# The second mixture of experts in three shares, with the later shares placed between the expert tiles

### Which function is being tuned?

```python
    def _L1_ffn_ref(x, ln_gamma, ln_beta, router_w, gate_up_w, down_w):
        ...
        logits = jnp.clip(xf @ router_w.T, -CLAMP, CLAMP)
        m = jnp.max(logits, axis=-1, keepdims=True)
        e = jnp.exp(logits - m)
        probs = e / (jnp.sum(e, axis=-1, keepdims=True) + ROUTER_EPS)
        probs = jnp.clip(probs, ROUTER_EPS, 1.0)
        topk_p, topk_i = jax.lax.top_k(probs, TOP_K)
        dense_gate = jnp.zeros((N, N_EXPERTS), probs.dtype).at[jnp.arange(N)[:, None], topk_i].add(topk_p)
        out = jnp.zeros_like(xf)
        for eid in range(N_EXPERTS):
            xe = xf * dense_gate[:, eid:eid + 1]
            gu = xe @ gate_up_w[eid].T
            gate, up = jnp.split(gu, 2, axis=-1)
            hidden = jax.nn.silu(gate) * up
            out = out + hidden @ down_w[eid].T
        return x + out.reshape(B, S, D)
    ...
    x = x + _layernorm(_L1_ffn_ref(_layernorm(x, axis=-1), ...), axis=-1)
```

### Which lines change?

The second mixture has three shares (3, 3 and 2 batches, 12, 12 and 8 tiles, with 32, 32 and 24 slots). Only the first is placed before the experts. The placing of the others is cut into steps (a generator that yields after each), and VectorE does some steps behind its work of every tile slot: four in a slot from slot 1 on for share 1, three from slot 22 on for share 2. ScalarE scales the rows of the second choice two to a slot, from slots 12 and 37 on, and TensorE counts the ranks behind slots 7 and 30. The ranks of the later shares take the second bank of the tile transposes, so that the transposes of this mixture have one bank, and each waits for the copy of the one before.

```diff
-SHARES = (Shares(4, 4), Shares(3, 5))
+SHARES = (Shares(4, 4), Shares(3, 3, 2))
...
@@ route_slot_vector
                     v.wait_ge(sg("lg_out"), BATCH + b + 1)
-                    place1(v, h)
+                    place1_keys(v, h)
+                    if h == 0:
+                        at_once(place1(v, 0))
@@ route_slot_scalar
-                h = places_at(1, s - 1, ROUTE_LAG)
-                if h is not None:
-                    second_rows(h)
+                if places_at(1, s - 1, ROUTE_LAG) == 0:
+                    at_once(second_rows(0))
...
             if s == BATCH + 1:
-                h = places_at(1, BATCH, ROUTE_LAG)
-                if h is not None:
-                    second_rows(h)
                 share(SHARES[1].n - 1)
-                second_rows(SHARES[1].n - 1)
@@ route_tensor
-                h = places_at(1, s, ROUTE_LAG)
-                if h is not None:
-                    rank(pe, 1, h)
-            rank(pe, 1, SHARES[1].n - 1)
+                if places_at(1, s, ROUTE_LAG) == 0:
+                    rank(pe, 1, 0)
@@ choose (and so in second_choice, weights, count_rows, sorted_places, tile_experts)
             vdo(v, nc.vector.tensor_reduce(m32[:, 0, tl], of(key), AX, ALU.max))
+            yield
             vdo(v, nc.vector.tensor_tensor(of(t8), of(key), wide(m32[:, 0]), ALU.is_equal))
+            yield
...
@@ ranked
-            cols = bank[:, RANK_B[n], (k * TILES + tl.start) * EXPERTS:(k * TILES + tl.stop) * EXPERTS]
+            at = XT + 1 if n == 1 and tl.start else RANK_B[n]
+            cols = bank[:, at, (k * TILES + tl.start) * EXPERTS:(k * TILES + tl.stop) * EXPERTS]
@@ experts
+        PLACE_FROM, PLACE_RATE = {1: 1, 2: 22}, {1: 4, 2: 3}
+        SECOND_FROM, RANK_AT = {1: 12, 2: 37}, {1: 7, 2: 30}
+
+        def turned_at(n, m):
+            return XT + m % 2 if n == 0 else XT
...
-                    nc.tensor.transpose(bank[:, XT + m % 2, 0:P], xr[:, m // 4 % 2, m % 4, :], ident).then_inc(sg("x_turned"), 1)
+                    if n == 1:
+                        need(pe, "xT_in", s, at0)
+                    nc.tensor.transpose(bank[:, turned_at(n, m), 0:P], xr[:, m // 4 % 2, m % 4, :], ident).then_inc(sg("x_turned"), 1)
...
+                beside(s)
...
@@ place1
-            for step in PLACING:
-                step(v, 1, h)
-                if step is second_choice:
-                    weights(v, 1, h)
+            yield from first_choice(v, 1, h)
+            yield from second_choice(v, 1, h)
+            yield from weights(v, 1, h)
+            yield from count_rows(v, 1, h)
+            yield from sorted_places(v, 1, h)
             for b in SHARES[1].batches(h):
                 for t in range(b * TPB, (b + 1) * TPB):
                     i = nc.vector.tensor_scalar(xe[0][:, t, :], rows1[:, t, :], gain[:, 0, t:t + 1], None, ALU.mult)
-                i.then_inc(sg("xe0_ready"), 1)
+                    if t == (b + 1) * TPB - 1:
+                        i.then_inc(sg("xe0_ready"), 1)
+                    yield
+            yield from tile_experts(v, 1, h)
+
+        def place_slot_vector(v, s):
+            for h in range(1, SHARES[1].n):
+                if s >= PLACE_FROM[h]:
+                    if h not in placing:
+                        placing[h] = place1(v, h)
+                    for _ in range(PLACE_RATE[h]):
+                        if next(placing[h], "done") == "done":
+                            break
...
-            experts_vector(v, 1)
+            experts_vector(v, 1, lambda s: place_slot_vector(v, s))
...
+            def place_slot_scalar(s):
+                for h in range(1, SHARES[1].n):
+                    if s >= SECOND_FROM[h]:
+                        if h not in turning:
+                            turning[h] = second_rows(h)
+                        for _ in range(2):
+                            if next(turning[h], "done") == "done":
+                                break
+
+            experts_scalar(act, 1, place_slot_scalar)
...
-            experts_tensor(pe, 1)
+            experts_tensor(pe, 1, lambda s: [rank(pe, 1, h) for h in range(1, SHARES[1].n) if s == RANK_AT[h]])
```

More of the change, by code:

```diff
@@ L995, in front_vector @@
                     for step in PLACING:
-                        step(v, 0, h)
+                        at_once(step(v, 0, h))
             asked_of["memory"] = (branch, fresh)
@@ L999, in front_vector @@
             for h in range(SHARES[0].n):
-                weights(v, 0, h)
+                at_once(weights(v, 0, h))
         def shared_product(v, b):
@@ L1188, in share_of, with at_once @@
             return tl, (lambda a: a[:, tl, :]), (lambda a: a[:, tl, None].broadcast_to([P, SHARES[n].tiles[h], EXPERTS]))
+        def at_once(steps):
+            for _ in steps:
+                pass
         def choose(v, dst, n, h):
@@ L1193, in choose @@
             vdo(v, nc.vector.tensor_reduce(m32[:, 0, tl], of(key), AX, ALU.max))
+            yield
             vdo(v, nc.vector.tensor_tensor(of(t8), of(key), wide(m32[:, 0]), ALU.is_equal))
+            yield
             vdo(v, nc.vector.tensor_tensor(of(t8), of(t8), par("rank8")[:, None, :].broadcast_to([P, tl.stop - tl.start, EXPERTS]),
                                            ALU.mult))
+            yield
             vdo(v, nc.vector.tensor_reduce(m32[:, 0, tl], of(t8), AX, ALU.max))
+            yield
             vdo(v, nc.vector.tensor_tensor(of(dst), of(t8), wide(m32[:, 0]), ALU.is_equal))
+            yield
         def first_choice(v, n, h):
-            choose(v, hot[0], n, h)
+            yield from choose(v, hot[0], n, h)
         def second_choice(v, n, h):
@@ L1207, in second_choice @@
             vdo(v, nc.vector.scalar_tensor_tensor(of(key), of(hot[0]), -3.0e38, of(key), ALU.mult, ALU.add))
-            choose(v, hot[1], n, h)
+            yield
+            yield from choose(v, hot[1], n, h)
             nc.vector.tensor_tensor(of(hot[2]), of(hot[0]), of(hot[1]), ALU.add).then_inc(sg("hot_ready"), 1)
+            yield
         def weights(v, n, h):
@@ L1229, in count_rows @@
                                                  ALU.mult, ALU.add)
+                if e % 4 == 3 and e < EXPERTS - 1:
+                    yield
             vdo(v, i)
+            yield
             c8 = of(t8).rearrange("p t e -> p (t e)").rearrange("p (e t) -> p e t", e=EXPERTS)
@@ L1330, in need, with experts_tensor @@
                 eng.wait_ge(sg(name), base + value)
-        def experts_tensor(pe, n):
+        def experts_tensor(pe, n, beside=lambda s: None):
             at0 = n * SLOTS
@@ L1371, in slot, with experts_scalar @@
                     i.then_inc(sg("y_done"), 1)
+                beside(s)
             tiles_on(n, slot)
-        def experts_scalar(act, n):
+        def experts_scalar(act, n, beside=lambda s: None):
             at0 = n * SLOTS
@@ L1381, in slot @@
                     need(act, "gu_done", s - 1, at0)
-                    nc.scalar.activation(xT2[:, m % 2, :], bank[:, XT + m % 2, 0:P], ACT.Identity).then_inc(sg("xT_in"), 1)
+                    nc.scalar.activation(xT2[:, m % 2, :], bank[:, turned_at(n, m), 0:P], ACT.Identity).then_inc(sg("xT_in"), 1)
                 if has(n, s, 1):
@@ L1392, in slot, with experts_vector @@
                     nc.scalar.activation(hTb[:, o, :], bank[:, HT + o, 0:MID], ACT.Identity).then_inc(sg("hT_in"), 1)
+                beside(s)
             tiles_on(n, slot)
-        def experts_vector(v, n):
+        def experts_vector(v, n, beside=lambda s: None):
             at0 = n * SLOTS
@@ L1844, in lead1, with place1_keys @@
                                     ALU.add).then_inc(sg("xa_ready"), 1)
+        def place1_keys(v, h):
+            tl, of, wide = share_of(1, h)
+            vdo(v, nc.vector.tensor_scalar(of(lg), of(lg), -10000.0, 10000.0, ALU.max, ALU.min))
+            vdo(v, nc.vector.tensor_reduce(m32[:, 0, tl], of(lg), AX, ALU.max))
+            nc.vector.tensor_tensor(of(key), of(lg), wide(m32[:, 0]), ALU.subtract).then_inc(sg("key_ready"), 1)
         def place1(v, h):
@@ L1848, in place1 @@
             m1 = lambda k: m32[:, k, tl]
-            vdo(v, nc.vector.tensor_scalar(of(lg), of(lg), -10000.0, 10000.0, ALU.max, ALU.min))
-            vdo(v, nc.vector.tensor_reduce(m1(0), of(lg), AX, ALU.max))
-            nc.vector.tensor_tensor(of(key), of(lg), wide(m32[:, 0]), ALU.subtract).then_inc(sg("key_ready"), 1)
             v.wait_ge(sg("pr_ready"), 1 + h + 1)
             vdo(v, nc.vector.tensor_reduce(m1(0), of(pr), AX, ALU.add))
+            yield
             vdo(v, nc.vector.tensor_scalar(m1(0), m1(0), 1e-8, None, ALU.add))
+            yield
             vdo(v, nc.vector.reciprocal(m1(1), m1(0)))
+            yield
             vdo(v, nc.vector.tensor_tensor(of(pr), of(pr), wide(m32[:, 1]), ALU.mult))
+            yield
             vdo(v, nc.vector.tensor_scalar(of(pr), of(pr), 1e-8, 1.0, ALU.max, ALU.min))
+            yield
```

(24 more changed lines are left out.)

### Where does the old version spend its time?

How to read it: one execution, slowest core, us unless ns; L and a number is a source line. 1 busy time by engine, 2 the same in 40 slices (tenths; PEclk the granted TensorE clock), 3 DMA queues, 4 the chain that set the end, 5 groups by cost and what they waited for, 6 DMA issues and landing times. The chain is left out here.

```text
span 1111.0 us, 15462 instructions
## 1 busy us (share of the span) xinstructions
PE 768.4 (69%) x3624; PEld 436.1 (39%) x3624; DVE 722.6 (65%) x2047; ACT 560.4 (50%) x1299; POOL 589.1 (53%) x639
## 2 busy tenths in 40 slices
PE   3682888656699999756648888888824349999600
PEld 2321555343466666422213333333313326666400
DVE  5657888694343334679569999999958463333533
ACT  1251211372255455357677777777745245455633
POOL 3102343255771171688228888888854767270174
PEclk9686555656899999977759999999965559999855
DMA  9400000000233252410000000000000024342132
GB/s 343 126 1 0 2 0 0 1 1 33 72 119 91 78 136 73 153 27 19 0 0 1 0 0 0 0 0 0 0 1 1 33 73 129 97 127 84 58 80 81
DMA packets 70894, 56.76 MB, mean 51 GB/s; under 512 B 5680, under 2 KB 66096, under 8 KB 70192
## 3 DMA queue, kind: packets, MB, share of 16 engines
q1 hardware_dynamic: 62352, 35.70, 10.9%
q0 software_dynamic: 8192, 16.79, 4.8%
q10 hardware_dynamic: 288, 3.54, 0.7%
HBM read 29.28 MB, written 26.74 MB: 50 GB/s over the span
## 5 line engine op out<-in xcount | busy, mean ns | idle before, releaser
L1290 POOL DMA_INDIRECT big<-made_rows,row_of x128 | 123.5, 965 | 174.0 <-issue 78.9
L1778 POOL TENSOR_TENSOR scratch<-scratch 128x512 f32<-128x512 f32 x128 | 160.7, 1271 | 71.3 <-ACT scratch L1748 36.1
L1405 DVE TENSOR_TENSOR scratch<-scratch,bank 128x256 f32<-128x256 f32 x160 | 67.2, 421 | 171.2 <-ACT scratch L1387 167.2
L1353 PE MATMUL bank<-experts_up,scratch 128*128 x320 | 167.9, 607 | 2.9 <-ACT scratch L1382 2.9
L1275 POOL DMA_INDIRECT sorted_rows<-big,row_of x128 | 124.6, 974 | 66.5 <-issue 36.9
L1692 DVE TENSOR_TENSOR_SCAN scratch<-bank,scratch 128x512 f32<-128x512 f32 x128 | 153.0, 1211 | 0.0
L1796 PE MATMUL bank<-scratch,pk 128*128 128x512 f32 x256 | 137.6, 621 | 1.2 <-POOL scratch L1778 0.4
L207 POOL TENSOR_TENSOR rstd<-var,pow_c 128x4 f32<-128x4 f32 x72 | 78.6, 1092 | 73.0 <-DVE var L190 39.3
L1741 ACT ACTIVATE bank<-big,scratch 128x512 f32 (+1 forms) x128 | 88.4, 691 | 53.9 <-DVE scratch L1692 53.4
L1387 ACT ACTIVATE scratch<-bank 128x256 f32<-128x256 f32 x160 | 61.3, 383 | 95.7 <-PE bank L1353 95.6
L1369 PE MATMUL bank<-experts_down,scratch 128*128 x640 | 98.6, 277 | 0.1
(11 more groups left out here) (265 smaller groups left out, 1530.8 us busy)
## 6 DMA issues: line engine op xcount, KB each, us to landing
scratch<-sorted_rows SPq DMA_DIRECT2D x40, 256.0 KB
made_rows<-scratch SPq DMA_DIRECT2D x40, 256.0 KB, 2.4
sorted_rows<-zeros SPq DMA_DIRECT2D x1, 3072.0 KB, 29.3
sorted_rows<-zeros SPq DMA_DIRECT2D x1, 2560.0 KB, 21.3
experts_up<-up ACTq DMA_DIRECT2D x1, 2304.0 KB, 10.2
xres<-x SPq DMA_DIRECT2D x4, 512.0 KB, 9.2
sorted_rows<-big,row_of POOLq DMA_INDIRECT x128, 2.2
big<-made_rows,row_of POOLq DMA_INDIRECT x128, 2.6
```

The lines of the kernel that those rows point to most:

```text
L1290: nc.gpsimd.indirect_dma_start(dst[k][:, t, :], None, made_d[n][h][:, :], bass.IndirectOffsetOnAxis(ap=row_of[:, k, t:t + 1], axis=0)).the ...
L1353: nc.tensor.matmul(bank[:, GU + o, :], xT2[:, o, :], experts_up[:, e, :], start=True, stop=True).then_inc(sg("gu_done"), 1)
L1778: nc.gpsimd.tensor_tensor(yc8[:, s % 8], sta[:, s % 4], cs[:, s % 4], ALU.mult).then_inc(sg("yc_ready"), 1)
```

### What were the times without the change?

| | us |
|---|---|
| median of 3 runs (1114.2 to 1117.26) | 1114.7 |
| the profiled execution, its own time | 1112.87 |
| its span | 1111.0 |
| TensorE busy | 768.4 |
| VectorE busy | 722.6 |
| ScalarE busy | 560.4 |
| GpSimd busy | 589.1 |

### What did the forecast say?

TensorE, one tile slot every 1.63 us, and behind it the GpSimd gathers were taken to bound the second mixture. The terms -30 + 13.1 + 4.5 + 6 give about -6 us: 1108.5 us, range 1096 to 1119.

### Faster or slower?

Faster: a run takes 0.74% less time than it did.

The kernel after takes 1107.82 us (median of six runs, 1104.21 to 1111.39) against 1115.73 us for the kernel before (median of six, 1114.20 to 1118.52): a ratio of 0.9926, with a 95% interval of 0.9907 to 0.9945. That is 8.3 us less, and by the interval 6.1 to 10.4 us less. The profiled execution is the slowest of the six (1111.39 us, span 1109.6 us), and it is behind already ahead of the second mixture's tile slots: the last scatter of share 0, which both kernels place ahead of the slots, stands at 899.48 us in the trace before and at 904.26 us in the one after. So stretches are compared from that scatter on.

The account below looks back on a forecast made before the run.

Parts of the forecast that it names:

- The end: Behind the last expert tile: 24 of the last share's 40 gathers move ahead of the experts' end, -30 us at 1.25 us each.
- Eight more slots: Second mixture's tile slots: three shares pad to 88 slots instead of 80, +13.1 us.
- The first boundary: Between shares 0 and 1: late scatters, ending near 961, put the first matmul behind it near 968 instead of 962, +6 us.
- The second boundary: Between shares 1 and 2: the load waits for a late store and the first slots are slow, +4.5 us.
- The steps between slots: Share 1 placed between tiles: no ScalarE scaling before the first expert matmul, -1.7 us; its 24 scatters start near 931.
- The way to the slower side: Fourteen slots of share 1's placing: VectorE keeps TensorE's clock low, 2.4 to 2.5 us a slot, +11 us, 1120 us; slower 0.22.

### Why was the prediction right, and where a step of it missed?

The forecast was 1108.5 us, 6 us less than before; measured were 1107.82 us, 8.3 us less (6.1 to 10.4), and 6.2 us less in the two profiled executions when both are counted from the same scatter.

**The main cause of the gain** is that a last share of 8 tiles instead of 20 ends VectorE's waits for gathers behind the last expert tile: 28.8 us of waits before, none after, and that stretch falls from 64.8 to 35.6 us. Eight more tile slots and the boundaries between shares, less 2.0 us gained at the start, take 23.1 us of it back. The kernel before with the three shares and nothing else of the change took 0.9925 of its time, the whole change 0.9926. The kernel after with the two old shares and only the steps took 1.0219 of it.

**The end, -30 us expected, -29 measured.** The size was right; what bounds the stretch now was not seen. The forecast counted gathers in front of the end and those behind it, as if they went on setting the end. They do not: with 8 of the last 16 gathers left out the stretch took the same 35.6 us. It is now VectorE's work on eight batches, 3.80 us each from the third on. The last gather is issued only 3.3 us ahead of the adds that need it, so at 8 tiles the two limits nearly meet, and that counting gathers alone gave the right size is luck in part. That fewer gathers gain nothing there is shown; a smaller last share was not run.

**Eight more slots, +13.1 us expected.** A slot still takes 1.63 to 1.64 us, and there are 88 instead of 80.

**The first boundary, +6 us expected for the first matmul behind it.** It was +2.6 us, counted from the last scatter (65.1 us against 62.6). The mechanism was the expected one: the load waited for the late scatters of share 1. The mis-sized piece is the way from the end of the last scatter to the matmul: 7 us were allowed, from 961 to 968 us, and it took 4.6 us (964.80 to 969.40). The scatters themselves ended about 1 us earlier than expected once the 4.8 us by which the whole trace is late are taken off. From the start of the last scatter to the load's issue are 2.5 us, and from there to the transpose 2.8 us. The Trainium skill (DMA: Bandwidth & Descriptors, section Anatomy of one DMA — SWDGE (gpsimd) path) puts the fixed part of a transfer that GpSimd issues at about 2.0 us, most of it the receipt that the last byte has landed. The trace agrees for the scatter, with its 2.5 us until the load could go.

**The second boundary, +4.5 us expected.** In the trace of the kernel after this was too small: the three slots across it lost 6.4 us, and the slots behind the first boundary about 1 us more than before. With the load issued ahead of the store the boundary lost nothing and the kernel took 1102.60 us, 5.4 us less by the ratios, whose intervals overlap. The too small loss here and the too large one at the first boundary cancelled: from the last scatter to the last tile copied out the change cost 23.1 us, and the forecast's terms add up to 23.6. That they agree so closely is luck. With half of the last gathers left out, a change that does not act before the end, the second boundary lost 4.4 us and the same stretch cost 20.2 us more than before. So one trace tells these terms to some 3 us, and the term of 4.5 us, read at one boundary, lies in that spread.

**The steps between slots.** Placing the later shares in steps between the tile slots was forecast to help the start by 1.7 us and to delay the scatters. The start gained 2.0 us against the kernel before. Against three shares placed at once it gained 6.4 us (6.1 instead of 12.5 us behind the last scatter), and the late scatters took that back at the first boundary, which lost 9.0 instead of 2.6 us. So the steps are worth nothing that these runs can tell, within some 3 us (by the intervals of the two ratios, 0.9926 and 0.9925).

**The way to the slower side** that the forecast named, a TensorE clock that stays low through the slots with steps (2.4 to 2.5 us a slot; the two slow slots behind the boundary before took 2.44 and 2.58), did not come. The windows of the kernel after (stretch and its length, busy us and instructions of PE, PEld, DVE, ACT and POOL, granted clock, DMA share, GB/s) show the slots with steps of share 1, the first boundary, the plain slots and the second boundary:

```profile
911.00:961.00 50.00, 49.64 (x263) 32.32 (x262) 33.24 (x137) 31.19 (x101) 20.11 (x21) 0.97 0.31 90
961.00:977.00 16.00, 10.32 (x42) 6.51 (x42) 5.71 (x28) 4.09 (x13) 2.88 (x4) 0.79 0.21 66
977.00:1022.00 45.00, 45.00 (x248) 30.37 (x247) 19.92 (x69) 27.60 (x91) 28.06 (x30) 1.00 0.41 119
1022.00:1036.00 14.00, 9.56 (x45) 6.47 (x44) 2.90 (x9) 4.51 (x14) 9.96 (x11) 0.88 0.40 112
```

VectorE was busy for 33.2 of 50 us there, and TensorE for 49.6 at a granted clock of 0.97 of full speed. In the windows of the two boundaries, where TensorE stood still for 5.36 and 4.44 us, the mean grant was 0.79 and 0.88, and the slot behind the first pause opened 3.27 us before the next one instead of 1.64. So one or two slots behind a pause were slow, and not fourteen.

### What carries over to other kernels?

Where the last part of a pipeline is gathered after the compute has ended, count what each engine still has to do there, and shrink the last part only until the next engine's own work fills the stretch; here that is 8 batches on VectorE, 3.80 us each from the third on. Put the price of a cut beside its gain: eight more slots, a second boundary and the late scatters at the first cost 23 of the 29 us. Try the cut by itself first: the kernel before with nothing but the third share gave the whole gain. And look at the order in which one queue issues loads and stores at a boundary: with one load issued ahead of one store the second boundary lost nothing, where it had lost 6.4 us in one trace and 4.4 in another. The Trainium skill (DMA: Bandwidth & Descriptors, section Rules for kernel authors) has the rule for overlapping a transfer with compute: issue it early and wait for it late. The trace agrees, with 1.64 us for each slot across that boundary.

### What had not been expected of the hardware

Kernels that do the same work up to the second mixture reach it at different times. The last scatter of share 0 stands at 899.5 us in the kernel before and at 896.7 in the one with three shares placed at once. In the four kernels built on the code after it stands at 904.3 (the kernel after), 907.6 (the steps with the old shares), 902.7 (half of the last gathers left out) and 902.3 (the load ahead). Part of it is the clock granted to TensorE in the first mixture. From 285 to 312 us the mean was 0.81 of full speed in the kernel before and 0.84 in the one with three shares placed at once, and 0.62 in each of the four others. Between two matmuls of this stretch the kernel after lost 3.9 us to the kernel before (28.6 us from 283.46 to 312.05, against 24.7 from 281.34 to 305.99). The grants go with the code here and not with the single execution, but there is one trace of each kernel, and what makes the difference was not tried. A change of this size is read from stretches with a common mark, not from one span.
